# The convolution's last tap written three columns to the left, its tail kept by two copies a round, and two layer norms on one set of statistics

## The chip, the cores and the metric

The kernel runs on one core of a Trainium2 chip. The metric is the device time of one execution in microseconds (us), of which a run takes the median of several. The engines are called as in the profile: PE is TensorE (PEld its weight loads), DVE is VectorE, ACT is ScalarE, POOL is GpSimd, and SP issues the DMAs.

## The reference

Eight sequences of 1024 tokens with 512 features pass a state-space block and a quantised FFN, each with its residual and a layer norm; the FFN norms its own input once more.

```python
xz = x @ W_in + b_in                       # 512 -> 2 x 1024
x_proj, z = split(xz)
x_conv = causal_conv4(x_proj) + conv_b     # depthwise, over the tokens
h = tanh(x_conv[t] @ A + h)                # 16 states, token by token
y = sigmoid(z) * (h @ C.T + Dp * x_conv)
x1 = layernorm(x + y @ W_out + b_out)      # norm 1, eps 1e-5
n  = layernorm(x1) * gamma + beta          # norm 2, eps 1e-5
z  = silu(n @ w1 + b1) @ w2 + b2           # w1, w2: int weights, scales per group of 128
out = layernorm(x1 + x1 + 0.5 * z)         # norm 3 (the FFN's residual, then the block's)
```

## The kernel before

The 1024 tokens are cut into 16 chunks of 64 tokens of all 8 sequences, so a chunk has 512 columns. The program runs 19 rounds. In round r four chunks are in work: `f` = r is projected and convolved, `m` = r - 1 gets its recurrence's read-out, its gate and its output projection, `b` = r - 2 gets norms 1 and 2 and the FFN, `d` = r - 3 is turned back, gets norm 3 and is stored. So rounds 0 and 1 fill, rounds 2 to 15 are nearly alike, and rounds 16 to 18 drain.

The order on every engine is written out by hand; all waits are on semaphores. A round has two parts.

- The start. PE does `x_proj` for eight tiles of 128 channels, between them `h_select`, `turn_back` and the transposes `norm_T`. ACT runs the rest of the recurrence (`h_step`, counts in `CHAIN_IN_B`), `xp_evac` (projection from PSUM to `xp`, behind a head of PAD = 3 columns for each sequence), `ln_apply` of norms 1 and 2, and `nT_evac`. DVE does `residual`, `ln_stats`, `ln_finish`, `ln_shift` and the first CONV_B = 11 steps of the convolution for each tile of a pair (`conv_b`). POOL raises the variances to the power -0.5 (`ln_rstd`).
- The FFN in STEPS = 18 steps. In step s PE computes four groups of `fc1` and four tiles of `fc2` of two steps earlier, with parts of `z_proj` or `out_proj` between them; three PSUM banks go round (`BANK`). ACT reads the first group (`fc1_first`), DVE adds the others (`fc1_group`); the reads of `fc2` are shared (`on_dve`); POOL adds ACT's. The remaining steps of the convolution stand in steps 4 to 8 (`CONV_A`, `conv_in_a`), ahead of `u_proj` after step 8. `h_step` of the next chunk stands from step 9 on.

The convolution works pair by pair: tap 0, taps 1 and 2 into `conv_acc`, then (j = 3) the tail copy, which puts the last three input columns into the head for the next chunk, and then the last tap, in place over the input:

```python
nc.vector.tensor_copy(x[:, :, 0:PAD], x[:, :, T:T + PAD]).then_inc(s_conv, 1)
...
nc.vector.scalar_tensor_tensor(x[:, :, PAD:PAD + T], x[:, :, PAD:PAD + T],
                               col(COL_CW + KC * e + PAD), acc,
                               ALU.mult, ALU.add).then_inc(s_conv, 1)
```

`xc_copy` (ACT) copies the result to `xc`, `u_proj` (PE) reads it from `xp`. Norm 1 is statistics of `xr`, then `ln_apply` from `xr` to `xr`; norm 2 takes its own statistics of the result and writes `nrm`. POOL's `x1_bias` adds half of the fc2 bias to x1 in steps 8 to 11 and leaves `x1b`, to which `residual2` of the next round adds the FFN. Once `x1b` is there, SP loads the next `xr`.

Lines that the rows show: L438 `xp_evac`, L445 `xc_copy`, L450 `ln_apply`, L472 `fc1_first`, L501 `fc2_read`, L506 `u_part_evac`, L691, L696, L700 and L702 the convolution's steps, L721 `ln_shift`, L749 `fc1_group`, L768 `fc2_add`, L787 `gate_v`, L888 `x_bias`, L892 `ln_rstd`, L899 `x1_bias`, L910 POOL's `fc2_add`, L964 the halving of the bias, L1019 `norm_T`, L1070 `fc2`, L1092 `u_proj`, L1114 `h_select`.

## Time and profile before

| | |
|---|---|
| median of 3 runs | 2314.71 us (2314.2 to 2316.74) |
| the profiled execution's own time | 2315.67 us |
| its span, first to last instruction | 2313.9 us |
| PE busy | 2141.3 us (93%) |
| DVE busy | 1893.2 us (82%) |
| ACT busy | 1619.7 us (70%) |
| POOL busy | 1327.3 us (57%) |
| mean granted clock of PE | 0.98 |

Busy times are sums over instructions of one execution; matmuls overlap, so a busy PE is not PE at its peak. A row of a timeline gives the start, the duration, the engine, the line, and, if the engine was idle before it, for how long and what ended that. An engine with busy time to spare can still be the one that others wait for in one stretch.

### The profile page before, as it was taken

The page shows a single profiled execution, that of the slowest core. Times are in us where ns is not written, and L with a number is a line of the kernel's source. Part 1 is how long each engine was busy: PE and PEld are TensorE (multiplying, and loading weights), DVE is VectorE, ACT ScalarE, POOL GpSimd, SP SyncE. Part 2 cuts the span into 40 slices and gives each one's busy share as a digit, 9 for nine tenths or more (in the row PEclk, how much of TensorE's full clock was granted, in tenths as well). Part 3 has the DMA queues.
Part 4 walks back from the last instruction along what each step waited for, and adds up shares of the span by engine and source line. Part 5 has one row for each costly group of instructions (what it writes and reads, how often), then busy time and mean ns, then how long its engine had stood idle before and what let it go on. Part 6 is the DMA issues. An engine that isn't in the chain of part 4 may idle for free.

```text
span 2313.9 us, 32497 instructions
## 1 busy us (share of the span) xinstructions
PE 2141.3 (93%) x10112; PEld 927.3 (40%) x10112; DVE 1893.2 (82%) x3010; ACT 1619.7 (70%) x3217; POOL 1327.3 (57%) x1054
## 2 busy tenths in 40 slices
PE   5889999999999999999999999999999999988966
PEld 2333444434444343444434344443444434334422
DVE  7568798887978889797888979888897888976777
ACT  2566777768777686777768677776877768676565
POOL 0335747476473746747376574747657374674746
PEclk8899999999999999999999999999999999998989
DMA  5410101000000000101000010100000000000000
GB/s 163 136 52 1 37 1 46 10 26 30 19 28 10 28 28 19 37 1 46 10 28 28 19 37 1 46 10 28 28 19 28 10 28 28 19 19 3 35 11 26
DMA packets 14443, 68.43 MB, mean 30 GB/s; under 512 B 1424, under 2 KB 2064, under 8 KB 9024
## 3 DMA queue, kind: packets, MB, share of 16 engines
q1 hardware_dynamic: 14272, 66.36, 8.3%
q8 instruction: 81, 1.33, 0.2%
q14 instruction: 90, 0.74, 0.1%
HBM read 49.58 MB, written 16.78 MB: 29 GB/s over the span
## 4 chain that ended last, share of the span: by engine, by line
PE 70%; DVE 15%; issue 10%; ACT 4%; DMA 1%; POOL 0%; DVEq 0%; ACTq 0%; POOLq 0%; SPq 0%
PE work L973 8%; PE work L974 8%; PE work L975 8%; PE work L1058 7%; PE work L1070 7%; PE work L1059 7%; PE work L1071 7%; DVE ffn_tmp L749 5%; PE acc L973 4%; PE acc L975 3%; PE acc L974 3%; DVE conv_acc L696 3%; DVE zT L768 2%; PE work L1139 2%; PE work L1092 1%
## 5 line engine op out<-in xcount | busy, mean ns | idle before, releaser
L749 DVE SCALAR_TENSOR_TENSOR ffn_tmp<-work,par,ffn_tmp 128x512 f32<-128x512 f32 x768 | 571.9, 745 | 133.6 <-PE work L1059 106.0
L910 POOL TENSOR_TENSOR zT<-zT,tmp 128x512 f32<-128x512 f32 x416 | 541.6, 1311 | 194.9 <-ACT tmp L501 191.5
L768 DVE SCALAR_TENSOR_TENSOR zT<-work,par,zT 128x512 f32<-128x512 f32 x544 | 403.9, 743 | 156.6 <-PE work L1071 156.5
L903 POOL TENSOR_TENSOR f_ring<-ffn_tmp,f_ring 128x512 f16<-128x512 f32 x256 | 310.9, 1214 | 354.6 <-ACT f_ring L486 350.8
L501 ACT ACTIVATE tmp<-work,par 128x512 f32<-128x512 f32 x416 | 284.0, 683 | 300.1 <-PE work L1071 295.2
L1070 PE MATMUL work<-f_ring,q 128*128 128x512 f16 x1024 | 390.1, 381 | 52.9 <-DVE ffn_tmp L749 38.8
L973 PE MATMUL work<-xT_ring,win 128*128 128x512 f16 x1024 | 392.1, 383 | 37.3 <-DVE xT_ring L675 18.4
L1058 PE MATMUL work<-nT,q 128*128 128x512 f16 x1024 | 391.5, 382 | 19.6 <-ACT zT L501 7.8
L974 PE MATMUL work<-xT_ring,win 128*128 128x512 f16 x1024 | 391.5, 382 | 0.0
L975 PE MATMUL work<-xT_ring,win 128*128 128x512 f16 x1024 | 391.1, 382 | 0.0
L1059 PE MATMUL work<-nT,q 128*128 128x512 f16 x1024 | 390.6, 381 | 0.0
L1071 PE MATMUL work<-f_ring,q 128*128 128x512 f16 x1024 | 388.0, 379 | 0.0
L528 ACT ACTIVATE h_sb<-h_sb,u_sb 128x1 f32<-128x1 f32 x1024 | 299.5, 293 | 27.8
L472 ACT ACTIVATE ffn_tmp<-work,par 128x512 f32<-128x512 f32 x256 | 198.3, 775 | 79.4 <-PE work L1059 79.2
L920 POOL TENSOR_TENSOR y_ring<-gy,y_ring 128x512 f16<-128x512 f32 x128 | 149.6, 1169 | 168.7 <-DVE y_ring L801 168.7
L696 DVE SCALAR_TENSOR_TENSOR conv_acc<-xp,par,conv_acc 128x512 f32<-128x512 f32 x256 | 242.8, 978 | 0.0
L1070 PEld LDWEIGHTS work<-f_ring,q 128*128 128x128 f16 x1024 | 99.5, 97 | 265.7 <-DVE ffn_tmp L749 103.8
L973 PE MATMUL acc<-wout,y_ring 128*128 128x512 f16 x512 | 195.1, 381 | 0.6 <-POOL y_ring L920 0.6
L975 PE MATMUL acc<-wout,y_ring 128*128 128x512 f16 x512 | 194.0, 379 | 0.0
L974 PE MATMUL acc<-wout,y_ring 128*128 128x512 f16 x512 | 194.0, 379 | 0.0
L1058 PEld LDWEIGHTS work<-nT,q 128*128 128x128 f16 x1024 | 100.2, 98 | 186.2 <-issue 23.4
L973 PEld LDWEIGHTS work<-xT_ring,win 128*128 128x128 f16 x1024 | 101.4, 99 | 179.3 <-issue 38.8
(84 smaller groups left out, 3026.5 us busy)
## 6 DMA issues: line engine op xcount, KB each, us to landing
conv_acc<-xT_dram SPq DMA_DIRECT2D x32, 512.0 KB, 3.8
xr<-x_dram SPq DMA_DIRECT2D x16, 1024.0 KB, 4.8
out_dram<-x1b SPq DMA_DIRECT2D x15, 1024.0 KB, 3.9
x1b<-q_dram SPq DMA_DIRECT2D x4, 1024.0 KB, 4.8
ffn_tmp<-q_dram SPq DMA_DIRECT2D x4, 1024.0 KB, 4.8
x1b<-win_dram SPq DMA_DIRECT2D x2, 1024.0 KB, 8.2
ffn_tmp<-win_dram SPq DMA_DIRECT2D x2, 1024.0 KB, 6.7
x1b<-wout_dram SPq DMA_DIRECT2D x1, 1024.0 KB, 4.8
```

Source lines behind the costliest of these rows:

```text
L696: nc.vector.scalar_tensor_tensor(acc, x[:, :, j:j + T], col(COL_CW + KC * e + j), acc, ALU.mult, ALU.add).then_inc(s_conv, 1)
L749: nc.vector.scalar_tensor_tensor(fa[:, s % 2, :], bank(c, "fc1", (s, g))[:, :], col(COL_S1 + KD * s + g), fa[:, s % 2, :], ALU.mult, ALU.a ...
L768: nc.vector.scalar_tensor_tensor(zT[:, m, :], src[:, :], scale, zT[:, m, :], ALU.mult, ALU.add).then_inc(s_zd, 1)
L903: nc.gpsimd.tensor_tensor(f_ring[:, s % 3, 1, :], fs[:, s % 2, :], f_ring[:, s % 3, 0, :], ALU.subtract).then_inc(s_flo, 1)
L910: nc.gpsimd.tensor_tensor(zT[:, m, :], zT[:, m, :], tmp[:, m - 2, :], ALU.add).then_inc(s_zp, 1)
L973: nc.tensor.matmul(out, lhs_hi, rhs_hi, start=start, stop=False)
L974: nc.tensor.matmul(out, lhs_hi, rhs_lo, start=False, stop=False)
L975: return nc.tensor.matmul(out, lhs_lo, rhs_hi, start=False, stop=stop)
L1058: nc.tensor.matmul(out, w, nT[:, 0, g, :], start=True, stop=False)
L1059: nc.tensor.matmul(out, w, nT[:, 1, g, :], start=False, stop=True).then_inc(s_p1, 1)
L1070: nc.tensor.matmul(out, w, f_ring[:, k % 3, 0, :], start=True, stop=False)
L1071: nc.tensor.matmul(out, w, f_ring[:, k % 3, 1, :], start=False, stop=True).then_inc(s_p2, 1)
```

## The change

It has two parts.

The convolution: the last tap writes its result at columns 0 to 63 of `xp` instead of 3 to 66, so that the input's last three columns stay where they are. The tail copy drops out of `conv_step`: a pair takes 4 steps a tile, not 5, CONV_B and `CONV_A` are counted anew, and `xc_copy` and `u_proj` read columns 0 to 63. The tails are kept by `keep_tail`, half of the tiles at a time: tiles 0 to 3 in step 10, tiles 4 to 7 at the start of the next round, ahead of `residual`. `xp_evac` waits for it.

The norms: norm 1 leaves mean 0 and variance v / (v + eps), so norm 2 of it is one map of the same `xr`, with the variance v (1 + eps) + eps^2. `ln_finish` writes both variances, one `ln12_rstd` on 8 columns replaces two on 4, and `ln_shift` follows for both. ACT writes norm 2 straight from `xr`, behind tile 3's `xp_evac`. Norm 1 is applied by ACT in steps 8 to 11 (`x1_apply`) and leaves `x1b`; POOL's `x1_bias` is gone. The fc2 bias is now `b2_sc`, one number per partition, added by the first read of each fc2 tile; it is loaded with 4-byte pieces. `CHAIN_IN_B` is in another order.

```diff
@@ -69,12 +69,13 @@
 SEL_W = 2 * P - NS
-CONV_B = 11
-CONV_A = {4: 4, 5: 4, 6: 4, 7: 4, 8: 2}
+CONV_B = 9
+CONV_A = {4: 3, 5: 3, 6: 3, 7: 3, 8: 2}
+STEP_PAD = 10
 STEP_U = 8
...
 CHAIN_A = {9: 4, 10: 6, 11: 6, 12: 6, 13: 6, 14: 5, 15: 6, 16: 4, 17: 6}
-CHAIN_IN_B = (4, 5, 2, 0, 4)
+CHAIN_IN_B = (4, 5, 4, 2, 0)
 GATE_POOL = 4
...
@@ -394,8 +395,11 @@
...
             for dst, src in ((a_sb[:, :, :], a_d), (selu[:, :], selu_d), (selh[:, :, :, :], selh_d),
-                             (ct_raw, ct_d), (ident[:, :], ident_d), (bout[:, :], bout_d), (b2h[:, :], b2_d)):
+                             (ct_raw, ct_d), (ident[:, :], ident_d), (bout[:, :], bout_d)):
                 sp.dma_start(dst, src).then_inc(s_const, 16)
+            sp.dma_start(b2_sc[:, :], b2_d[0:1, :].rearrange("o (k p) -> p (o k)", p=P),
+                         allow_slow_non_contiguous=True).then_inc(s_const, 16)
             def body(R):
...
@@ -435,20 +439,28 @@
...
                     act.wait_ge(s_xc, nth(c - 1, 8, e + 1))
+                    act.wait_ge(s_pad, nth(c - 1, 2, 1 + e // (KE // 2)))
                 nc.scalar.activation(xp[:, e, :, PAD:PAD + T], heads(work[XP_BANK[e]][:, :]), ACT.Identity,
...
             def xc_copy(c, e):
-                act.wait_ge(s_conv, nth(c, 5 * KE, 10 * (e // 2) + 9 + e % 2))
+                act.wait_ge(s_conv, nth(c, 4 * KE, 8 * (e // 2) + 7 + e % 2))
                 if ran(c - 1):
                     act.wait_ge(s_v, nth(c - 1, 8, e + 1))
-                nc.scalar.activation(xc[:, e, :, :], xp[:, e, :, PAD:PAD + T], ACT.Copy).then_inc(s_xc, 1)
+                nc.scalar.activation(xc[:, e, :, :], xp[:, e, :, 0:T], ACT.Copy).then_inc(s_xc, 1)
             def ln_apply(c, n, t, dst, src, done):
...
                                      scale=rstd[:, n, t:t + 1]).then_inc(done, 1)
+            def x1_apply(c, t):
+                if t == 0:
+                    if ran(c - 1):
+                        act.wait_ge(s_out, nth(c - 1, 16, 16))
+                ln_apply(c, 0, t, x1b, xr, s_x1b)
...
@@ -491,15 +503,15 @@
...
                         act.wait_ge(s_zt_ps, nth(c - 1, 4, 4))
-                    dst = zT[:, m, :]
+                    nc.scalar.activation(zT[:, m, :], bank(c, "fc2", (k, m))[:, :], ACT.Identity,
+                                         bias=b2_sc[:, m:m + 1], scale=col(COL_S2 + m)).then_inc(s_za, 1)
                 else:
...
                         act.wait_ge(s_zp, nth(c, N_ZADD, n_zadd(k - 1, m)))
-                    dst = tmp[:, m - 2, :]
-                nc.scalar.activation(dst, bank(c, "fc2", (k, m))[:, :], ACT.Copy,
-                                     scale=col(COL_S2 + KD * k + m)).then_inc(s_za, 1)
+                    nc.scalar.activation(tmp[:, m - 2, :], bank(c, "fc2", (k, m))[:, :], ACT.Copy,
+                                         scale=col(COL_S2 + KD * k + m)).then_inc(s_za, 1)
             def u_part_evac(c):
...
@@ -566,12 +580,9 @@
...
                         xp_evac(R.f, e)
-                    if R.has_b and e == 2:
-                        for t in range(TT):
-                            ln_apply(R.b, 0, t, xr, xr, s_x1)
                     if R.second and e == 7:
                         h3_evac(R.m)
-                    if R.has_b and e == 4:
+                    if R.has_b and e == 3:
                         for t in range(TT):
...
@@ -615,6 +626,8 @@
...
                             fc2_read(R.b, s - LAG, m)
+                    if R.has_b and STEP_X1B <= s < STEP_X1B + TT:
+                        x1_apply(R.b, s - STEP_X1B)
                     if R.has_m and s == 2:
...
@@ -695,30 +708,42 @@
...
                                                    ALU.mult, ALU.add).then_inc(s_conv, 1)
-                elif j == KC - 1:
-                    nc.vector.tensor_copy(x[:, :, 0:PAD], x[:, :, T:T + PAD]).then_inc(s_conv, 1)
                 else:
-                    nc.vector.scalar_tensor_tensor(x[:, :, PAD:PAD + T], x[:, :, PAD:PAD + T],
+                    nc.vector.scalar_tensor_tensor(x[:, :, 0:T], x[:, :, PAD:PAD + T],
                                                    col(COL_CW + KC * e + PAD), acc,
                                                    ALU.mult, ALU.add).then_inc(s_conv, 1)
+            def keep_tail(c, half):
+                e = slice(half * KE // 2, (half + 1) * KE // 2)
+                dve.wait_ge(s_u_ps, nth(c, 1, 1))
+                dve.wait_ge(s_xc, nth(c, 8, (half + 1) * KE // 2))
+                nc.vector.tensor_copy(xp[:, e, :, 0:PAD], xp[:, e, :, T:T + PAD]).then_inc(s_pad, 1)
             def ln_stats(c, n, src, src_sem, t):
                 dve.wait_ge(src_sem, nth(c, 4, t + 1))
-                nc.vector.bn_stats(stats[:, n // 2, t, :], src[:, t, :]).then_inc(s_st[n], 1)
+                nc.vector.bn_stats(stats[:, n, t, :], src[:, t, :]).then_inc(s_st[n], 1)
             def ln_finish(c, n):
...
                     dve.wait_ge(s_st[n], nth(c, 4, t + 1))
-                    nc.vector.bn_aggr(mv[:, n, t, :], stats[:, n // 2, t, :]).then_inc(s_mv[n], 1)
+                    nc.vector.bn_aggr(mv[:, n, t, :], stats[:, n, t, :]).then_inc(s_mv[n], 1)
                 dve.wait_ge(s_mv[n], nth(c, 4, 4))
-                nc.vector.tensor_scalar(veps[:, n, :], mv[:, n, :, 1], EPS, None, ALU.add).then_inc(s_ve[n], 1)
+                if n == 0:
+                    nc.vector.tensor_scalar(veps[:, 1, :], mv[:, 0, :, 1], 1.0 + EPS, EPS * EPS,
+                                            ALU.mult, ALU.add).then_inc(s_ve[0], 1)
+                    nc.vector.tensor_scalar(veps[:, 0, :], mv[:, 0, :, 1], EPS, None, ALU.add).then_inc(s_ve[0], 1)
+                else:
+                    nc.vector.tensor_scalar(veps[:, 2, :], mv[:, 1, :, 1], EPS, None, ALU.add).then_inc(s_ve[1], 1)
             def ln_shift(c, n):
-                dve.wait_ge(s_rs[n], nth(c, 1, 1))
-                nc.vector.scalar_tensor_tensor(nmr[:, n, :], mv[:, n, :, 0], -1.0, rstd[:, n, :],
+                q = n // 2
+                dve.wait_ge(s_rs[q], nth(c, 1, 1))
+                nc.vector.scalar_tensor_tensor(nmr[:, n, :], mv[:, q, :, 0], -1.0, rstd[:, n, :],
                                                ALU.mult, ALU.mult).then_inc(s_nm[n], 1)
...
@@ -804,33 +830,29 @@
...
                         for i in range(2):
-                            conv_step(R.f, n // 5, n % 5, i)
+                            conv_step(R.f, n // 4, n % 4, i)
             def body(R):
+                if R.has_f and R.has_m:
+                    keep_tail(R.m, 1)
                 if R.has_b:
...
                     ln_finish(R.b, 0)
-                if R.has_b:
-                    ln_shift(R.b, 0)
                 conv_b(R, 0, 1)
                 if R.has_b:
-                    for t in range(TT):
-                        ln_stats(R.b, 1, xr, s_x1, t)
-                    ln_finish(R.b, 1)
-                conv_b(R, 1, 2)
-                if R.has_b:
                     ln_shift(R.b, 1)
+                    ln_shift(R.b, 0)
+                conv_b(R, 1, 4)
                 if R.has_m and not R.second:
                     h_parts(R.m)
-                conv_b(R, 2, 3)
-                conv_b(R, 3, 9)
+                conv_b(R, 4, 7)
                 if R.has_b:
...
                         nT_lo(R.b, k)
-                conv_b(R, 9, CONV_B)
+                conv_b(R, 7, CONV_B)
                 if R.has_b:
...
@@ -857,10 +879,12 @@
...
                             if i == (2 if s > 0 else 3):
-                                ln_stats(R.d, 2, x1b, s_r2, s - STEP_R2)
+                                ln_stats(R.d, 1, x1b, s_r2, s - STEP_R2)
                         if R.has_f:
...
                                 conv_step(R.f, pair, j, tile)
+                        if R.has_f and R.has_next and s == STEP_PAD and i == 3:
+                            keep_tail(R.f, 0)
                         if R.has_m and s % 2 == 0 and GATE_POOL <= s // 2 < KE:
...
@@ -887,16 +911,15 @@
...
                 nc.gpsimd.tensor_tensor(xr[:, t, :], xr[:, t, :], bout[:, :], ALU.add).then_inc(s_xb, 1)
-            def ln_rstd(c, n):
-                pool.wait_ge(s_ve[n], nth(c, 1, 1))
-                nc.gpsimd.tensor_tensor(rstd[:, n, :], veps[:, n, :], neg_half[:, :], ALU.pow)\
-                    .then_inc(s_rs[n], 1)
-            def x1_bias(c, t):
-                pool.wait_ge(s_x1, nth(c, 4, t + 1))
-                if ran(c - 1):
-                    pool.wait_ge(s_out, nth(c - 1, 16, 16))
-                nc.gpsimd.tensor_tensor(x1b[:, t, :], xr[:, t, :], b2h[:, :], ALU.add).then_inc(s_x1b, 1)
+            def ln12_rstd(c):
+                pool.wait_ge(s_ve[0], nth(c, 2, 2))
+                nc.gpsimd.tensor_tensor(rstd[:, 0:2, :], veps[:, 0:2, :], neg_half[:, :, :], ALU.pow)\
+                    .then_inc(s_rs[0], 1)
+            def ln3_rstd(c):
+                pool.wait_ge(s_ve[1], nth(c, 1, 1))
+                nc.gpsimd.tensor_tensor(rstd[:, 2, :], veps[:, 2, :], neg_half[:, 0, :], ALU.pow)\
+                    .then_inc(s_rs[1], 1)
             def silu_lo(c, s):
```

Round 2 at its start on DVE, behind the residual and the first statistics, before (`stats` and `mv` are the statistics, `veps` the variances, `nmr` the shifts, `h_hi` and `h_lo` the halves of the states):

```order
L715 BN_AGGR mv<-stats 128x2 x4
L717 TENSOR_SCALAR veps<-mv 128x4
L721 SCALAR_TENSOR_TENSOR nmr<-mv,rstd 128x4
L691 TENSOR_SCALAR conv_acc<-xp,par 128x512 x2
L708 BN_STATS stats<-xr 128x6 x4
L715 BN_AGGR mv<-stats 128x2 x4
L717 TENSOR_SCALAR veps<-mv 128x4
L696 SCALAR_TENSOR_TENSOR conv_acc<-xp,par,conv_acc 128x512 x2
L721 SCALAR_TENSOR_TENSOR nmr<-mv,rstd 128x4
L775 CAST h_hi<-h_sb 128x64
L777 TENSOR_TENSOR h_lo<-h_sb,h_hi 128x64
L696 SCALAR_TENSOR_TENSOR conv_acc<-xp,par,conv_acc 128x512 x2
```

And with the change:

```order
L733 BN_AGGR mv<-stats 128x2 x4
L737 TENSOR_SCALAR veps<-mv 128x4
L739 TENSOR_SCALAR veps<-mv 128x4
L704 TENSOR_SCALAR conv_acc<-xp,par 128x512 x2
L746 SCALAR_TENSOR_TENSOR nmr<-mv,rstd 128x4 x2
L709 SCALAR_TENSOR_TENSOR conv_acc<-xp,par,conv_acc 128x512 x4
L713 SCALAR_TENSOR_TENSOR xp<-xp,par,conv_acc 128x8x64 x2
L801 CAST h_hi<-h_sb 128x64
L803 TENSOR_TENSOR h_lo<-h_sb,h_hi 128x64
L704 TENSOR_SCALAR conv_acc<-xp,par 128x512 x2
```

The second set of statistics and both tail copies are gone, both shifts stand next to each other behind the first convolution step, and `h_hi` stands behind the first pair's last tap.

Steps 4 and 5 on DVE in round 2, before (`ffn_tmp` is an fc1 group's sum, `zT` an fc2 tile's, COPY the tail copy, `xp<-xp,par,conv_acc` the last tap):

```order
L696 SCALAR_TENSOR_TENSOR conv_acc<-xp,par,conv_acc 128x512
L749 SCALAR_TENSOR_TENSOR ffn_tmp<-work,par,ffn_tmp 128x512
L696 SCALAR_TENSOR_TENSOR conv_acc<-xp,par,conv_acc 128x512
L749 SCALAR_TENSOR_TENSOR ffn_tmp<-work,par,ffn_tmp 128x512
L696 SCALAR_TENSOR_TENSOR conv_acc<-xp,par,conv_acc 128x512
L768 SCALAR_TENSOR_TENSOR zT<-work,par,zT 128x512
L700 COPY xp<-xp 128x8x3
L749 SCALAR_TENSOR_TENSOR ffn_tmp<-work,par,ffn_tmp 128x512
L768 SCALAR_TENSOR_TENSOR zT<-work,par,zT 128x512
L700 COPY xp<-xp 128x8x3
L749 SCALAR_TENSOR_TENSOR ffn_tmp<-work,par,ffn_tmp 128x512
L702 SCALAR_TENSOR_TENSOR xp<-xp,par,conv_acc 128x8x64
```

And with the change:

```order
L709 SCALAR_TENSOR_TENSOR conv_acc<-xp,par,conv_acc 128x512
L774 SCALAR_TENSOR_TENSOR ffn_tmp<-work,par,ffn_tmp 128x512
L709 SCALAR_TENSOR_TENSOR conv_acc<-xp,par,conv_acc 128x512
L774 SCALAR_TENSOR_TENSOR ffn_tmp<-work,par,ffn_tmp 128x512
L794 SCALAR_TENSOR_TENSOR zT<-work,par,zT 128x512
L709 SCALAR_TENSOR_TENSOR conv_acc<-xp,par,conv_acc 128x512
L774 SCALAR_TENSOR_TENSOR ffn_tmp<-work,par,ffn_tmp 128x512
L794 SCALAR_TENSOR_TENSOR zT<-work,par,zT 128x512
L713 SCALAR_TENSOR_TENSOR xp<-xp,par,conv_acc 128x8x64
L774 SCALAR_TENSOR_TENSOR ffn_tmp<-work,par,ffn_tmp 128x512
L713 SCALAR_TENSOR_TENSOR xp<-xp,par,conv_acc 128x8x64
L774 SCALAR_TENSOR_TENSOR ffn_tmp<-work,par,ffn_tmp 128x512
```

The two copies are gone, and the fourth convolution operation of step 4 has moved into step 5.

ACT from the end of step 8 on in round 3, before (`tmp` is fc2_read, `conv_acc<-work` the evacuation of bank u, `ffn_tmp<-work,par` fc1_first, `h_sb<-h_sb,u_sb` the recurrence, `gth` the gate):

```order
L501 ACTIVATE tmp<-work,par 128x512 x2
L445 ACTIVATE xc<-xp 128x512
L506 ACTIVATE conv_acc<-work 128x512
L472 ACTIVATE ffn_tmp<-work,par 128x512
L485 ACTIVATE ffn_tmp<-ffn_tmp 128x512
L486 ACTIVATE f_ring<-ffn_tmp 128x512
L522 ACTIVATE h_sb<-h_sb 128x1
L512 ACTIVATE u_sb<-work 128x64
L528 ACTIVATE h_sb<-h_sb,u_sb 128x1 x4
L501 ACTIVATE tmp<-work,par 128x512 x2
L544 ACTIVATE gth<-work,par 128x512
L472 ACTIVATE ffn_tmp<-work,par 128x512
```

And with the change:

```order
L513 ACTIVATE tmp<-work,par 128x512 x2
L455 ACTIVATE x1b<-xr,nmr,rstd 128x512
L450 ACTIVATE xc<-xp 128x512
L518 ACTIVATE conv_acc<-work 128x512
L484 ACTIVATE ffn_tmp<-work,par 128x512
L497 ACTIVATE ffn_tmp<-ffn_tmp 128x512
L498 ACTIVATE f_ring<-ffn_tmp 128x512
L534 ACTIVATE h_sb<-h_sb 128x1
L524 ACTIVATE u_sb<-work 128x64
L540 ACTIVATE h_sb<-h_sb,u_sb 128x1 x4
L513 ACTIVATE tmp<-work,par 128x512 x2
L455 ACTIVATE x1b<-xr,nmr,rstd 128x512
```

An application of norm 1 (`x1b<-xr,nmr,rstd`) stands behind the fc2 reads of each of steps 8 to 11, ahead of the copy of x_conv or of the gate.

## Rows read from the trace of the kernel before

**Rows 1.** section 1 of the page
```profile
PE 2141.3 (93%) x10112; PEld 927.3 (40%) x10112; DVE 1893.2 (82%) x3010; ACT 1619.7 (70%) x3217; POOL 1327.3 (57%) x1054
```

**Rows 2.** timeline of ScalarE, the evacuation of bank u in rounds 2 and 15 (start us, us, engine line op)
```profile
238.68 0.60 ACT L506 ACTIVATE conv_acc<-work 128x512 f32<-128x512 f32 x1 [0.68 <-PE work L1092]
...
2023.01 0.60 ACT L506 ACTIVATE conv_acc<-work 128x512 f32<-128x512 f32 x1 [0.68 <-PE work L1092]
```

**Rows 3.** busy time by stretch: us, PE, PEld, DVE, ACT, POOL busy, PEclk, DMA, GB/s
```profile
1020.00:1055.00 35.00, 31.52 (x137) 12.14 (x136) 34.93 (x51) 23.20 (x38) 27.38 (x22) 1.00 0.08 31
...
1066.00:1090.00 24.00, 24.00 (x115) 10.98 (x115) 16.20 (x24) 18.84 (x44) 17.64 (x16) 1.00 0.15 48
```

**Rows 4.** waits of PE from 204 to 2070 us: in total, times, longest
```profile
PE work L1070 <- DVE ffn_tmp L749: 37.5, 84, 0.9
```

**Rows 5.** timeline of VectorE, steps 5 and 7, and a bare pair
```profile
1035.50 0.55 DVE L700 COPY xp<-xp 128x24 f32<-128x24 f32 x1
1035.96 0.74 DVE L749 SCALAR_TENSOR_TENSOR ffn_tmp<-work,par,ffn_tmp 128x512 f32<-128x512 f32 x1
...
1052.93 0.86 DVE L700 COPY xp<-xp 128x24 f32<-128x24 f32 x1
1053.70 0.74 DVE L749 SCALAR_TENSOR_TENSOR ffn_tmp<-work,par,ffn_tmp 128x512 f32<-128x512 f32 x1
...
1131.33 0.29 DVE L700 COPY xp<-xp 128x24 f32<-128x24 f32 x2
```

**Rows 6.** groups of instructions over the whole run
```profile
L472 ACT ACTIVATE ffn_tmp<-work,par 128x512 f32<-128x512 f32 x256 | 198.3, 775 | 79.4 <-PE work L1059 79.2
...
L700 DVE COPY xp<-xp 128x24 f32<-128x24 f32 x128 | 36.7, 303 | 0.0
...
L501 ACT ACTIVATE zT<-work,par 128x512 f32<-128x512 f32 x48 | 31.2, 686 | 0.6
```

**Rows 7.** timelines of ScalarE and PE, the norm at the start of a round
```profile
1129.81 2.93 ACT L450 ACTIVATE ffn_tmp<-xr,nmr,rstd 128x512 f32<-128x512 f32 x4 [0.71 <-DVE nmr L721]
...
1132.97 1.04 PE L1019 MATMUL work<-ident,ffn_tmp 128*128 128x128 f32 x8
```

**Rows 8.** timelines of VectorE, PE and GpSimd in rounds 16 and 17
```profile
2082.12 0.16 DVE L721 SCALAR_TENSOR_TENSOR nmr<-mv,rstd 128x4 f32<-128x4 f32 x1 [1.13 <-POOL rstd L892]
...
2087.58 0.16 DVE L721 SCALAR_TENSOR_TENSOR nmr<-mv,rstd 128x4 f32<-128x4 f32 x1 [1.12 <-POOL rstd L892]
...
2088.37 0.22 PE L1114 MATMUL work<-h_hi,selh 128*48 128x64 f16 x1 [13.73 <-DVE h_lo L777]
...
2243.07 1.02 POOL L892 TENSOR_TENSOR rstd<-veps,neg_half 128x4 f32<-128x4 f32 x1
...
2264.08 1.27 POOL L899 TENSOR_TENSOR x1b<-xr,b2h 128x512 f32<-128x512 f32 x1
```

**Rows 9.** timeline of ScalarE, first read of a step, round 17
```profile
2254.84 0.78 ACT L472 ACTIVATE ffn_tmp<-work,par 128x512 f32<-128x512 f32 x1
...
2262.44 0.78 ACT L472 ACTIVATE ffn_tmp<-work,par 128x512 f32<-128x512 f32 x1
...
2285.02 0.78 ACT L472 ACTIVATE ffn_tmp<-work,par 128x512 f32<-128x512 f32 x1
```

**Rows 10.** timelines of ScalarE and PE in step 11
```profile
1077.59 0.77 ACT L472 ACTIVATE ffn_tmp<-work,par 128x512 f32<-128x512 f32 x1
...
1078.87 0.38 PE L1070 MATMUL work<-f_ring,q 128*128 128x512 f16 x1
```

**Rows 11.** timelines of VectorE in round 1, GpSimd and PE in round 0
```profile
111.85 1.94 DVE L700 COPY xp<-xp 128x24 f32<-128x24 f32 x2
...
19.59 0.92 POOL L964 TENSOR_SCALAR b2h<-b2h 128x512 f32<-128x512 f32 x1 [18.78 <-DMA b2h<-b_dram]
...
40.83 3.64 PE L1092 MATMUL work<-xp,a_sb 128*32 128x512 f32 x16 [5.60 <-issue]
```

**Rows 12.** busy time by stretch, columns as in rows 3
```profile
2092.00:2104.00 12.00, 9.10 (x34) 4.73 (x33) 6.00 (x9) 6.13 (x9) 0.00 (x0) 0.65 0.00 1
```

47 lines of the change are left out of this document (23 added, 24 removed).

## The prediction

> **What bounds the kernel now.** I read the page's first section first: TensorE (PE) is busy for 2141.3 of 2313.9 us [rows 1], so what is to be had lies in its waits and in its slow clock. The evacuations of the `u` bank come once a round; from round 2 to round 15 they advance from 238.68 to 2023.01 us, 137.3 us a round [rows 2]. So 14 rounds carry both the convolution and the FFN and are nearly alike, and what a round gains counts 14 times. Then I cut one of them into stretches [rows 3]: from 1020 to 1055 (steps 3 to 7) VectorE is busy for 34.93 of 35.00 us while PE has only 31.52 us of work; from 1066 to 1090 (steps 9 to 12) PE is busy throughout, VectorE for 16.20 and ScalarE for 18.84 of 24 us. The list of waits says the same: over 1866 us PE waited 37.5 us for VectorE's sums of fc1 groups, the largest item of the list by far [rows 4]. Thus: in steps 3 to 7 VectorE sets the time, elsewhere in a round PE does. The start of the round, where the norms are, is covered: the first transposes of the norm start at 1132.97 right behind other PE work, with no wait [rows 7]. It is not covered where no projection of a next chunk is left: PE waits 13.73 us in round 16 [rows 8], and about as long in round 17.
>
> **The tail copies.** The change removes four copies a round from the start of the round and four from steps 5 and 7. The first four lie where VectorE has slack and are worth nothing in rounds 2 to 15. The other four are in the VectorE-bound stretch. What one costs there is the distance from its start to that of the next instruction: 0.46 us at 1035.50, 0.77 at 1052.93. The other two met no GpSimd operation; a pair of that kind at the start of the round is busy for 0.29 us and holds the engine for 0.2 [rows 5]. That is 0.46 + 0.77 + 0.2 = 1.4 us in this round. All 128 copies were busy for 36.7 us, 303 ns each with their waits [rows 6], twice a bare one. Low end: the next SBUF operation takes over the wait, and 4 x 0.1 = 0.4 is left; high end 1.4. PE has 3.5 us idle in the stretch, so VectorE stays the bound after the cut and what it sheds should go to PE one for one. The chunks of three steps per FFN step where there were four and two also even out its load. I take 1.3 us: **14 x 1.3 = 18.2 us off**. The last tap itself has the same shape, sources and count; its target moves by 12 bytes a row, which I price at nothing either way.
>
> The two new copies (128x96) go where VectorE has slack: step 10 (PE-bound, 7.8 of 24 us idle) and ahead of the residual. Bounds from rows: 0.1 us, as a copy of a quarter of the size costs, and 0.74 us, a sum over 128x512 [rows 5], plus up to one GpSimd operation of 1.3 us. The cover is PE's work; without it they would cost at most 14 x 2 x 0.74 = 21 us. The evacuations that now wait for them read tails kept long before. By the Trainium skill (VectorE: DVE Perf Modes, section on Mode 2x_2P) an fp32 copy from SBUF to SBUF gives two elements a cycle, so 96 elements would differ from 24 by an estimated 0.04 us; that is near the low end and moves no term.
>
> **Statistics shared.** Gone per round: four statistics and their finish on VectorE, four ScalarE normalisations at the round's start, one GpSimd power, and in steps 8 to 11 four GpSimd additions. Added: four ScalarE normalisations in steps 8 to 11, one tiny operation. In rounds 2 to 15 the start gains nothing but slack, since PE does not wait for it; a possible earlier start of fc1's last group I leave to the range. VectorE's freed 3 us there end in a wait for PE, not in steps 3 to 7.
>
> In rounds 16 and 17 the chain is bare. The second shift came 5.46 us after the first (2082.12 to 2087.58) [rows 8]; now it comes where the first was, later by one tiny operation and by whatever the power costs on 8 elements. On 4 it takes 1.02 us [rows 8]; as an element-wise cost that could double (+1.0), as a fixed cost stay (+0). I take the middle, so 5.46 - 0.1 - 0.5 = 4.9 us, and **9.8 us off** for two rounds; in round 16 `h_parts`, which stood behind the second shift, moves with it. The Trainium skill (GPSIMD Engine Reference, section Elementwise) puts a GpSimd tensor-tensor operation at about 2.6 cycles an element over a fixed dispatch; by that, four more elements are an estimated 0.01 us, and the term would be 10.7 instead of 9.8. The rows speak against reading it so simply: 4 elements of the power take nearly what 512 of an addition take, 1.27 us [rows 8].
>
> In round 17 GpSimd is the bound: two steps take 7.60 us before its additions to x1 (2254.84 to 2262.44), and five take 22.58 with them (to 2285.02) [rows 9], 3.6 more than at 3.80 a step. Without them **3.5 us off**; ScalarE, with about 3.1 us of work a step, can carry the 0.73 us more.
>
> **What ScalarE takes over.** One normalisation takes 0.73 us of the engine (four in 2.93) [rows 7]. PE-bound steps last 6.05 or 6.4 us and ScalarE idles 5.2 us in 24, 1.3 a step: it holds. But it comes late. In step 10 it read the first group of step 11 at 1077.59, with no wait ahead of it; with 0.73 more it starts at 1078.32 and ends at 1079.10, while PE wants that bank again at 1078.87 [rows 10]. That is 0.2 to 0.3 us of wait there, and 0.05 to 0.1 each in steps 10 and 12: I take 0.4 a round, bounds 0 and 4 x 0.73 = 2.9: **14 x 0.4 = 5.6 us on**. The first reads of fc2 now carry a bias: from 686 ns (form with a scale alone) to 775 (scale and bias) [rows 6], 0.09 us in a place where PE already waits for ScalarE: **16 x 0.1 = 1.6 us on**. GpSimd gets easier in steps 8 to 11; it is waited for there by nobody.
>
> **Filling.** In round 1 VectorE works against GpSimd's weight conversion: a pair of copies took 1.94 us [rows 11], and PE has nothing left but to wait for the end of the convolution. **2.0 us off**, low end 0.3. The bias vector is now loaded in 4-byte pieces; the constants had landed by 19.6 us and PE first needs them at 40.8 [rows 11]: 21 us of cover, nothing. If a piecewise load outlasted that, its excess would be added once.
>
> **Sum**: 18.2 + 9.8 + 3.5 + 2.0 - 5.6 - 1.6 = 26.3 us off. The profiled execution took 2315.67 us, 0.96 above the median of the runs, so 2289.4 for it and **2288.4** against the median; rounds 2 to 15 should take 136.3 us.
>
> **Rivals.**
> A, the forecast, 2288: chance 0.60.
> B, the copies' waits stay with VectorE: the next SBUF operation meets the same GpSimd operation. Then 14 x 0.4 = 5.6 us instead of 18.2: 2301. For it: a dear copy is a bare one and a wait. Against: behind each dear copy came a sum from PSUM of 0.74 us that shows no such wait [rows 5], and PE stood still for it. 0.18.
> C, more comes back: copies 1.4 a round, no loss to late ScalarE, and in round 16 PE keeps its clock. Behind the 13.7 us wait it was granted 0.65 of full speed over 12 us, part at 1.2 and part at 2.4 GHz [rows 12]: 12 x 0.35 = 4.2 us of work undone. 2288.4 - 1.4 - 5.6 - 4.2 = 2277, and some us less if round 17 does the same and fc1 starts earlier each round. For it: the wait shrinks by 5 us. Against: some 8 us of it stay. 0.15.
> D, slower: in steps 8 to 11 each new normalisation delays PE by all of its 0.73 us. Then 2.9 instead of 0.4 a round, 35 us more, **2324**. It decides from the point where ScalarE has less than 0.73 us idle a step; rows 3 show 1.3. 0.04.
> The rest, 0.03, is no change: about half of D together with B.
>
> Measurement of this kernel can tell about 0.2%, 4.6 us. A, B and C are faster: 0.93; same 0.03; slower 0.04. The range is 2272 to 2304: A and B lie in it, and C down to 5 us below its own figure; the doubling of the power (1 us), the low value of round 1 and a ScalarE loss of 1 us a round (8 us) all stay inside.
>
> **What would show it.** Right: rounds 2 to 15 a good 1 us shorter; VectorE still nearly full in steps 3 to 7, PE's waits for its fc1 sums down by about 1 us a round; a new PE wait under 0.5 us near step 11 on ScalarE; PE's waits in rounds 16 and 17 5 us shorter; steps of 3.8 us throughout round 17. Wrong: the last tap or the other convolution steps dearer than 0.73 us where no GpSimd operation runs; idle VectorE in steps 3 to 7; ScalarE without idle time in steps 9 to 11; a wait of VectorE at either tail copy; an early PE wait on the constants.

## The result and the profile after

The changed kernel takes **2302.33 us** (median of 4 runs) beside 2314.45 for the kernel before on the same chip: ratio 0.9945, 95% interval 0.9927 to 0.9962. It is 12.1 us faster, where 26.3 were forecast. The profiled execution took 2303.29 us with a span of 2301.5, so 12.4 us less than the profiled one of before.

ScalarE's evacuations of bank `u` cut this into three parts, as in [rows 2]. Timeline of ScalarE, changed kernel:

```profile
238.02 0.60 ACT L518 ACTIVATE conv_acc<-work 128x512 f32<-128x512 f32 x1
...
2021.16 0.60 ACT L518 ACTIVATE conv_acc<-work 128x512 f32<-128x512 f32 x1
```

Up to the first of them 0.66 us were gained. From there to the second, 13 rounds, 1784.33 us became 1783.14: 137.26 a round became 137.16, **0.1 us instead of 0.8**. From the second to the end of the span 290.89 us became 280.34: 10.55 gained.

Busy time by stretch in the same two places as [rows 3], each 1 us earlier as the round is (columns as there):

```profile
1019.00:1054.00 35.00, 31.82 (x138) 12.26 (x137) 33.33 (x48) 23.36 (x39) 27.10 (x22) 1.00 0.08 31
1065.00:1089.00 24.00, 23.92 (x114) 10.79 (x114) 16.18 (x25) 20.49 (x47) 12.48 (x12) 1.00 0.19 66
```

VectorE did shed 1.6 us (34.93 to 33.33), but PE does only 0.3 us more work in the same time. VectorE now has idle time in steps 3 to 7, which the prediction named as a sign that it is wrong, and PE still waits for its sums. PE's waits for VectorE's sums of the FFN, from 204 to 2070 us in the kernel before (one line beside [rows 4], fc2's) and from 204 to 2060 us in the changed one (in total, times, longest):

```profile
PE work L1058 <- DVE zT L768: 7.5, 13, 0.6
...
PE work L1089 <- DVE ffn_tmp L774: 29.7, 57, 0.9
PE work L1077 <- DVE ffn_tmp L774: 10.5, 28, 0.5
```

So 37.5 + 7.5 = 45.0 us became 29.7 + 10.5 = 40.2.

One such wait closely, in the timelines of all engines, step 6 to 7:

```profile
1044.08 1.26 POOL L933 TENSOR_TENSOR zT<-zT,tmp 128x512 f32<-128x512 f32 x1 [0.83 <-ACT tmp L513]
1044.12 1.77 DVE L709 SCALAR_TENSOR_TENSOR conv_acc<-xp,par,conv_acc 128x512 f32<-128x512 f32 x1
...
1045.82 0.74 DVE L774 SCALAR_TENSOR_TENSOR ffn_tmp<-work,par,ffn_tmp 128x512 f32<-128x512 f32 x1
...
1046.70 0.38 PE L1089 MATMUL work<-f_ring,q 128*128 128x512 f16 x1 [0.76 <-DVE ffn_tmp L774]
...
1047.33 0.75 DVE L794 SCALAR_TENSOR_TENSOR zT<-work,par,zT 128x512 f32<-128x512 f32 x1 [0.78 <-PE work L1090]
```

A tap starts 0.04 us behind a GpSimd addition to zT and holds VectorE for 1.77 us, where a bare one takes 0.74 (a bare one is one that meets no GpSimd operation). The fc1 sum behind it comes late, PE waits 0.76 us for its bank; and right after that VectorE waits 0.78 us for PE. Two engines that wait for each other in turn: neither is full.

To see where in a round time goes, the starts of ScalarE's first read of each fc1 group (one a step; L472 before, L484 after) were taken from the timelines and averaged over 11 rounds. The distance to the next step, us (the rest, steps 0, 1, 3, 13 and 14, differs by 0.02 at most in sum):

| kernel | step 2 | 4 | 5 | 6 | 7 | 8 | sum 4 to 8 | 9 to 12 | 15 to next 0 | round |
|---|---|---|---|---|---|---|---|---|---|---|
| before | 5.72 | 7.22 | 8.13 | 6.80 | 8.00 | 8.11 | 38.26 | 26.78 | 38.16 | 137.26 |
| changed | 5.91 | 7.23 | 8.01 | 6.32 | 8.28 | 8.01 | 37.85 | 27.03 | 38.03 | 137.16 |

So of a steady round 0.41 us came from steps 4 to 8 and 0.13 from the start; 0.19 went in step 2 and 0.25 in steps 9 to 12. The first new tail copy meets nothing, the second meets GpSimd in every steady round, which the prediction also named as a sign against it. Timeline of VectorE:

```profile
1075.70 0.20 DVE L722 COPY xp<-xp 128x96 f32<-128x96 f32 x1
...
1115.98 1.27 DVE L722 COPY xp<-xp 128x96 f32<-128x96 f32 x1
```

Rounds 16 and 17, timelines of GpSimd and PE, beside [rows 8]:

```profile
2079.54 1.65 POOL L916 TENSOR_TENSOR rstd<-veps,neg_half 128x8 f32<-128x8 f32 x1 [3.77 <-DVE veps L739]
...
2082.07 0.22 PE L1133 MATMUL work<-h_hi,selh 128*48 128x64 f16 x1 [9.03 <-DVE h_lo L803]
...
2208.11 1.11 PE L1038 MATMUL work<-ident,ffn_tmp 128*128 128x128 f32 x4 [5.04 <-ACT ffn_tmp L455]
```

The wait in round 16 fell from 13.73 to 9.03 us, the one in round 17 from 9.81 to 5.04, although the power takes 1.65 us on 8 elements instead of 1.02 on 4. Behind the wait in round 16 PE's granted clock is as low as before; the window lies as far behind the end of the wait as the one of [rows 12], with its columns:

```profile
2085.70:2097.70 12.00, 9.13 (x35) 4.81 (x34) 6.02 (x9) 6.13 (x9) 0.00 (x0) 0.65 0.00 0
```

But round 17 doesn't run in steps of 3.8 us. Its ScalarE timeline:

```profile
2256.38 0.77 ACT L484 ACTIVATE ffn_tmp<-work,par 128x512 f32<-128x512 f32 x1
...
2259.71 0.69 ACT L513 ACTIVATE tmp<-work,par 128x512 f32<-128x512 f32 x1 [0.75 <-PE work L1090]
2260.29 0.80 ACT L455 ACTIVATE x1b<-xr,nmr,rstd 128x512 f32<-128x512 f32 x1
2261.00 0.77 ACT L484 ACTIVATE ffn_tmp<-work,par 128x512 f32<-128x512 f32 x1
```

This step, with a normalisation to x1, takes 4.62 us. ScalarE waits 0.75 us in it for PE, and only then come its last fc2 read, the normalisation and, right behind it, the first read of the next step. The four such steps take 4.49, 4.27, 4.62 and 4.26 us.

### The profile page after: what moved, and what is told of

Its sections match the earlier page's. It is cut to its first block, busy times and chain, and to the rows that moved or that the text cites. A ratio compares the mean times of both kernels' runs of the same rounds, so it can differ in the third digit from the quotient of the medians.

```text
span 2301.5 us, 32111 instructions
## 1 busy us (share of the span) xinstructions
PE 2144.6 (93%) x10112; PEld 930.7 (40%) x10112; DVE 1828.0 (79%) x2784; ACT 1615.5 (70%) x3217; POOL 1221.7 (53%) x973
## 4 chain that ended last, share of the span: by engine, by line
PE 68%; DVE 14%; issue 10%; ACT 5%; POOL 2%; DMA 1%; DVEq 0%; ACTq 0%; POOLq 0%; SPq 0%
PE work L992 8%; PE work L993 8%; PE work L994 7%; PE work L1089 7%; PE work L1077 7%; PE work L1078 7%; PE work L1090 7%; DVE ffn_tmp L774 5%; PE acc L992 4%; PE acc L994 3%; PE acc L993 3%; DVE conv_acc L709 2%; PE work L1158 2%; DVE xT_ring L688 2%; PE work L1111 1%
## 5 line engine op out<-in xcount | busy, mean ns | idle before, releaser
L933 POOL TENSOR_TENSOR zT<-zT,tmp 128x512 f32<-128x512 f32 x416 | 530.0, 1281 | 209.3 <-ACT tmp L513 205.7
L484 ACT ACTIVATE ffn_tmp<-work,par 128x512 f32<-128x512 f32 x256 | 198.0, 773 | 89.5 <-PE work L1078 89.5
L709 DVE SCALAR_TENSOR_TENSOR conv_acc<-xp,par,conv_acc 128x512 f32<-128x512 f32 x256 | 238.0, 964 | 0.0
```

The lines of the kernel that those rows point to most:

```text
L933: nc.gpsimd.tensor_tensor(zT[:, m, :], zT[:, m, :], tmp[:, m - 2, :], ALU.add).then_inc(s_zp, 1)
```

## The experiments

Two questions: which part of the change does what, and why 1.6 us shed by VectorE gave PE so little. Theories: *throughput* (the prediction's: VectorE's work sets the time of steps 3 to 7), *local lateness* (single operations that meet a GpSimd operation just ahead of a sum; what is saved elsewhere is lost to VectorE's own waits), and *ScalarE ate the gain*. Steps in us, as in the table above. The kernels ran on three chips, where the kernel before took 2314.62 to 2315.53 us, and each ratio is to the kernel before on the same chip:

| kernel | median | ratio to before, 95% | 2 | 4 | 5 | 6 | 7 | 8 | sum 4 to 8 | 9 to 12 | 15 to 0 | round |
|---|---|---|---|---|---|---|---|---|---|---|---|---|
| conv_only | 2324.46 | 1.0029 to 1.0057 | 5.73 | 7.22 | 8.01 | 6.32 | 8.28 | 8.00 | 37.83 | 26.79 | 39.18 | 137.80 |
| norm_only | 2307.75 | 0.9961 to 0.9984 | 5.91 | 7.22 | 8.13 | 6.80 | 8.00 | 8.12 | 38.27 | 27.04 | 38.04 | 137.55 |
| tails_back | 2307.42 | 0.9954 to 0.9979 | 5.91 | 7.22 | 8.16 | 6.32 | 8.28 | 8.01 | 37.99 | 27.04 | 38.07 | 137.32 |
| taps_where_before | 2300.30 | 0.9925 to 0.9950 | 5.91 | 7.22 | 7.66 | 6.71 | 8.01 | 8.11 | 37.71 | 27.03 | 38.04 | 137.00 |
| act_relief | 2296.01 | 0.9904 to 0.9931 | 5.72 | 7.22 | 8.01 | 6.32 | 8.28 | 8.00 | 37.83 | 26.78 | 38.03 | 136.71 |
| conv_only_copy_moved | 2309.07 | 0.9962 to 0.9983 | 5.73 | 7.23 | 8.01 | 6.32 | 8.28 | 8.01 | 37.85 | 26.78 | 38.11 | 136.80 |
| late_place | 2315.28 | 0.9992 to 1.0010 | 5.91 | 6.07 | 7.90 | 7.54 | 6.44 | 10.72 | 38.67 | 27.03 | 38.03 | 137.99 |
| place_odd_even | 2308.84 | 0.9968 to 0.9986 | 5.90 | 6.07 | 8.83 | 6.54 | 7.42 | 9.51 | 38.37 | 27.03 | 38.02 | 137.66 |
| place_b10 | 2276.69 | 0.9823 to 0.9850 | 5.91 | 6.07 | 7.90 | 6.07 | 6.86 | 8.65 | 35.55 | 27.04 | 38.03 | 135.32 |
| pool_small | 2248.19 | 0.9695 to 0.9722 | 5.91 | 6.64 | 6.67 | 6.07 | 6.66 | 8.00 | 34.04 | 27.03 | 38.04 | 133.34 |
| place_fine | 2254.60 | 0.9719 to 0.9745 | 5.91 | 6.07 | 6.83 | 6.07 | 6.85 | 8.38 | 34.20 | 27.04 | 38.06 | 133.55 |
| place_b11 | 2244.23 | 0.9680 to 0.9705 | 5.91 | 6.07 | 6.56 | 6.07 | 6.86 | 8.00 | 33.56 | 27.04 | 38.07 | 132.89 |

(Step 0 is 5.53 us in place_b10 and 5.07 or 5.08 elsewhere.)

### conv_only and norm_only: one part of the change each

```diff
 # conv_only: the kernel before, with
-CONV_B = 11
-CONV_A = {4: 4, 5: 4, 6: 4, 7: 4, 8: 2}
+CONV_B = 9
+CONV_A = {4: 3, 5: 3, 6: 3, 7: 3, 8: 2}
+STEP_PAD = 10
...
+                if R.has_f and R.has_m:
+                    keep_tail(R.m, 1)
 # norm_only: the changed kernel with all of that taken back
```

> Before plus the convolution's part alone: last tap three columns further left, two tail copies a round, and the counts 3, 3, 3, 3, 2; the norms, the additions to x1 on GpSimd and the fc2 bias as before. Local lateness (PE in steps 3 to 7 waits for single convolution operations that stand ahead of an fc1 sum and meet a GpSimd operation, so a copy taken out moves the wait and leaves VectorE idle): 0.3 to 0.6 us a round, so 4 to 8 us off before plus 2 us for the filling, 2304 to 2309. Throughput of VectorE (the prediction's reading): 18 + 2 us off, 2294. ScalarE ate the gain (the copies are worth 1.3 us a round and the new normalisations in steps 8 to 11 cost it again): also 2294, since ScalarE's new work isn't here.

> The changed kernel with the convolution of before (eight tail copies a round, counts 4, 4, 4, 4, 2). Local lateness: rounds 2 to 15 cost 0.1 to 0.4 us a round for ScalarE's late reads (2 to 6 us on), rounds 16 and 17 give 10 to 11 us: 2305 to 2310. ScalarE ate the gain: 1.2 us a round on, 2320. Prediction's reading: 9.8 + 3.5 off, 7.2 on: 2308.

norm_only came out as expected (2307.75). conv_only did not, for any theory: it is *slower* than before, by 0.3 to 0.6%. Steps 4 to 8 gain the same 0.4 us as in the whole change, but the stretch from step 15 to the next step 0 loses 1.02. The parts don't add: 9.3 us lost and 7.4 won alone, 12 won together. Timeline of conv_only, VectorE, ScalarE and PE at the start of a round:

```profile
1121.49 1.28 DVE L712 COPY xp<-xp 128x96 f32<-128x96 f32 x1
...
1129.86 2.93 ACT L453 ACTIVATE xr<-xr,nmr,rstd 128x512 f32<-128x512 f32 x4 [1.44 <-DVE nmr L729]
...
1132.70 0.67 ACT L441 ACTIVATE xp<-work,par 128x512 f32<-128x512 f32 x1
1133.42 0.39 PE L985 MATMUL work<-xT_ring,win 128*128 128x512 f16 x1 [0.54 <-ACT xp L441]
```

The second tail copy meets a GpSimd operation, takes 1.28 us and stands ahead of the first residual sum. The norm chain moves back by as much, ScalarE's four normalisations with it, and behind them on ScalarE's queue the evacuation for which PE then waits. In the changed kernel the copy takes as long (1.27 us) and costs nothing: the stretch takes 38.03 us with it and 38.04 without it (norm_only). That ScalarE's four normalisations, which are no longer there, are what makes the difference is argued; no run puts them back alone. That the copy is the cause in conv_only was a reading until it was moved:

```diff
                     ln_finish(R.b, 0)
+                if R.has_f and R.has_m:
+                    keep_tail(R.m, 1)
```

> The kernel with the convolution's part alone, its copy of the second four tails moved from ahead of the first residual sum to behind the end of the first norm's statistics, where VectorE waits 1.13 us for the power. In the kernel it is taken from, the copy held VectorE for 1.28 us (it met GpSimd's addition), the norm chain and ScalarE's normalisations came 1.4 us later, and PE waited for an evacuation of xp: step 15 to the next step 0 took 39.18 us against 38.16 before. If that copy is the cause: 38.1 to 38.2 again, 136.8 us a round, 13 to 15 us faster than conv_only, 2308 to 2312. If the last tap's or another part's place is the cause: 39 us stay, and 2324.

38.11 us and 136.80 a round, 2309.07: it was that copy. Its own timeline:

```profile
1122.08 0.22 DVE L712 COPY xp<-xp 128x96 f32<-128x96 f32 x1
...
1123.50 2.93 ACT L453 ACTIVATE xr<-xr,nmr,rstd 128x512 f32<-128x512 f32 x4 [0.24 <-DVE nmr L729]
```

### tails_back and taps_where_before: what the copies are worth

```diff
 # tails_back
+                if j == KC - 1 and pair >= 2:
...
+                    nc.vector.tensor_copy(scr[:, e - 4], x[:, :, T:T + PAD]).then_inc(s_tb, 1)
 # taps_where_before
-CONV_A = {4: 3, 5: 3, 6: 3, 7: 3, 8: 2}
+CONV_A = {4: 4, 5: 2, 6: 4, 7: 2, 8: 2}
...
+CONV_AT = {4: (0, 1, 2, 3, 4), 5: (0, 0, 0, 1, 2), 6: (0, 1, 2, 3, 4), 7: (0, 1, 2, 2, 2), 8: (0, 1, 1, 2, 2)}
```

> The changed kernel with four more copies a round, the tails of the last four tiles into a scratch tile just ahead of their last taps in steps 5 and 7, where before had them (14 rounds; in round 1 as well). Local lateness: 0.2 to 0.5 us a round, 3 to 7 us above the changed kernel. Throughput of VectorE: 1.3 us a round and 1 in round 1, 18 to 20 us above it, 2321.

> The changed kernel with every tap in the step and behind the sum where the kernel before had it (4, 2, 4, 2, 2 taps in steps 4 to 8), so that in these steps the copies alone are gone. From the start of step 4 to that of step 9 a steady round takes 38.26 us before and 37.85 with the change. If a copy's wait is taken over by its neighbours, this kernel takes 37.6 to 38.3 there, and stays within 6 us of the changed kernel. If the copies are worth 1.3 us a round and the spread 3, 3, 3, 3, 2 costs it again, 36.9 to 37.1, 10 to 13 us faster than the changed kernel.

`CONV_AT` says how many taps of a step lie ahead of each of its four products, and last how many there are.

Four copies put back cost 0.16 us a round. The medians lie 5.1 us apart, the spans of the profiled executions 3.1: 2.1 up to round 2, 2.1 in the 13 rounds and 1.1 back behind them. VectorE timeline of tails_back in step 5:

```profile
1039.84 0.78 DVE L713 COPY scr<-xp 128x24 f32<-128x24 f32 x1
1040.54 0.74 DVE L719 SCALAR_TENSOR_TENSOR xp<-xp,par,conv_acc 128x512 f32<-128x512 f32 x1
```

In the changed kernel the tap in that place takes 1.38 us and here 0.74: copy and tap share one wait for GpSimd, which falls on whichever comes first. Over steps 4 to 8 (means of 13 rounds) tails_back spends 1.28 us on the copies and 14.02 on the taps, the changed kernel 14.64 on the taps: half of what the copies show is waiting that a tap takes over.

With the taps left where before had them, so that only the copies go, 0.55 us of 38.26 is gained (norm_only, with the copies, takes 38.27, so the norms have no part in it). Here no tap takes a wait over: they are busy for 15.25 us in the kernel before and 15.27 without the copies. From its start to the next start the kernel before gives 0.46 + 0.08 us to the copies of step 5 and 0.77 + 0.08 to those of step 7. The first two gave nearly their price: step 5 fell from 8.13 to 7.66, step 6 by 0.09. Those of step 7 gave nothing (8.00 and 8.01). Timeline of VectorE in the kernel before, behind the dear copy of [rows 5]:

```profile
1053.70 0.74 DVE L749 SCALAR_TENSOR_TENSOR ffn_tmp<-work,par,ffn_tmp 128x512 f32<-128x512 f32 x1
1054.36 0.16 DVE L700 COPY xp<-xp 128x24 f32<-128x24 f32 x1
1054.44 0.73 DVE L787 SCALAR_TENSOR_TENSOR gy<-xc,par,work 128x512 f32<-128x512 f32 x1
1055.64 0.75 DVE L768 SCALAR_TENSOR_TENSOR zT<-work,par,zT 128x512 f32<-128x512 f32 x1 [0.46 <-PE work L1071]
```

And the same place in taps_where_before:

```profile
1051.69 0.75 DVE L817 SCALAR_TENSOR_TENSOR gy<-xc,par,work 128x512 f32<-128x512 f32 x1 [0.22 <-PE work L1162]
1053.25 0.75 DVE L798 SCALAR_TENSOR_TENSOR zT<-work,par,zT 128x512 f32<-128x512 f32 x1 [0.81 <-PE work L1094]
```

VectorE waited for PE right behind these copies already, 0.46 us, and without them it waits 0.22 + 0.81. They delayed nothing that PE needed.

The spread 3, 3, 3, 3, 2, which the prediction took for an improvement, costs 0.14 of the 0.55: step 6 gains 0.39 and step 8 0.10, while steps 5 and 7, now with three taps instead of two, lose 0.35 and 0.27.

### act_relief: what ScalarE took over

```diff
-                    nc.scalar.activation(zT[:, m, :], bank(c, "fc2", (k, m))[:, :], ACT.Identity,
-                                         bias=b2_sc[:, m:m + 1], scale=col(COL_S2 + m)).then_inc(s_za, 1)
+                    nc.scalar.activation(zT[:, m, :], bank(c, "fc2", (k, m))[:, :], ACT.Copy,
+                                         scale=col(COL_S2 + m)).then_inc(s_za, 1)
 # and x1b[:, t, 0:8], xr[:, t, 0:8] in x1_apply
```

> The changed kernel without the bias in ScalarE's three first reads of fc2, and with ScalarE's four normalisations to x1 in steps 8 to 11 on 8 of 512 columns (both leave work out). What ScalarE took over costs 0.44 us a steady round if the lengths of the steps are read rightly (0.19 in step 2, 0.25 in steps 9 to 12), so 6 us, and 1.5 to 3 us in round 17: 2293 to 2295. If ScalarE ate what the copies freed: 1.2 us a round, 18 in all: 2284.

This kernel leaves out the bias in ScalarE's reads and all but 8 columns of each normalisation to x1. Its time, 2296.01, is 1 us above the forecast. 0.45 us a round, where 0.44 was expected: 0.19 in step 2, 0.25 in steps 9 to 12. From the last evacuation of `u` to the end 277.79 us pass instead of 280.34: 2.55 us is what ScalarE's new work costs in the last rounds, 1.65 of it in steps 7 to 13 of round 17. The 13 rounds give 5.94, and up to the first of them 0.89 is lost: 5.94 + 2.55 - 0.89 = 7.60, the distance of the spans. So ScalarE cost something in a steady round, but no more than the prediction gave it, and did not eat the copies' gain.

### late_place and place_odd_even: the same work, other places

```diff
-    return [(q // 8, q // 2 % 4, q % 2) for q in range(a + (n * i + 3) // 4, a + (n * (i + 1) + 3) // 4)]
+    b = (0, 0, 0, n // 2, n)
+    return [(q // 8, q // 2 % 4, q % 2) for q in range(a + b[i], a + b[i + 1])]
```

place_odd_even takes `b` from a table: (0, 0, 0, 1, 3) in steps 4 and 6, (0, 0, 1, 2, 3) in 5 and 7, (0, 1, 1, 2, 2) in 8.

> The changed kernel with the same 14 convolution operations in the same steps 4 to 8, placed later within each step: none behind the sums 0 and 1 of a step, one behind sum 2, the rest behind sum 3, where ScalarE has the next group and three products pass before VectorE is due again (now one each stands behind sums 0, 1 and 2). VectorE's work is the same. Throughput of VectorE: no change, 2302 within 4 us. Local lateness: PE's waits for fc1 sums in steps 4 to 8 fall by half or more, 1.5 to 3.5 us a round, 20 to 50 us faster than the changed kernel: 2252 to 2282.

> The changed kernel with the same operations in the same steps, placed by step: in steps 4 and 6 one behind sum 2 and two behind sum 3, in steps 5 and 7 (a read of ch follows at their end) one each behind sums 1, 2 and 3, step 8 as in the changed kernel. In the kernel that placed them late everywhere step 4 fell from 7.23 to 6.07 us and step 7 from 8.28 to 6.44, while steps 6 and 8 rose, PE waiting for the read of ch and the last taps. Local lateness: step 4 at 6.1, steps 5 and 7 at 7 to 8, 6 at 6.1 to 7, 8 at 8.0: 1.5 to 3.5 us a round less, 2252 to 2282. Throughput of VectorE: within 4 us of the changed kernel.

Both forecasts of a gain failed: 13 and 6.5 us slower than the changed kernel. Yet they speak against throughput as well, which asked for no change within 4 us. Step 4 went from 7.23 to 6.07 us, step 7 to 6.44: there PE waits for nothing. The time came back elsewhere, as other waits. Timeline of PE, late_place, steps 5 and 6:

```profile
1038.48 0.39 PE L1078 MATMUL work<-nT,q 128*128 128x512 f16 x1 [1.05 <-DVE zT L795]
1045.13 0.39 PE L1078 MATMUL work<-nT,q 128*128 128x512 f16 x1 [1.29 <-DVE gy L814]
```

Taps at the end of a step delay the first read of fc2 in the next, and the read of `ch` (the product with C, which `gate_v` reads) at the end of an odd step; in step 8 PE waited 1.48 us (mean of 11 rounds) for the last taps, ahead of the `u` product. So a place has to be found for each tap. That there is too little room for 14 of them is a reading; no run tried every order.

### place_b10, place_fine, place_b11: fewer taps in the steps, each in its place

```diff
 # place_b10
-CONV_B = 9
-CONV_A = {4: 3, 5: 3, 6: 3, 7: 3, 8: 2}
+CONV_B = 10
+CONV_A = {4: 3, 5: 2, 6: 3, 7: 2, 8: 2}
+CONV_AT = {4: (0, 0, 0, 1, 3), 5: (0, 0, 0, 1, 2), 6: (0, 0, 0, 1, 3), 7: (0, 0, 0, 1, 2), 8: (0, 1, 1, 2, 2)}
 # place_fine and place_b11: besides
-                    if R.has_d and s == STEP_R2 + TT:
-                        ln_shift(R.d, 2)
+                        if R.has_d and s == STEP_R2 + TT and i == 2:
+                            ln_shift(R.d, 2)
-                conv_b(R, 4, 7)
+                conv_b(R, 4, 8)
-                conv_b(R, 7, CONV_B)
+                conv_b(R, 8, 10)
...
+                conv_b(R, 10, CONV_B)
```

> As the last, with two taps more at the start of the round (CONV_B 10), where VectorE waits for PE, and counts 3, 2, 3, 2, 2 in steps 4 to 8; in steps 5 and 7 one behind sum 2 and one behind sum 3. Steps 4 to 7 near PE's own 6.07 and 6.44 us each, step 8 at 8.0: 33.5 where the changed kernel takes 37.85, if the start of the round has room: 4 us a round less, 60 in all, 2240 to 2255. If the start has no room, its 38.03 us grow by up to 1.5 and half of the gain is left.

> place_b10 (135.3 us a round) with four operations moved on VectorE's queue: the third norm's shift ahead of the taps of step 4 (it stood behind one that met GpSimd, and the next sum of fc2 was 1.06 us late in step 5), the taps of step 8 behind sums 1 and 2 instead of 0 and 1, and one pair of taps of the start into VectorE's wait for the first transposed norm. Local lateness: step 5 from 7.90 to 7.0 to 7.4, step 8 from 8.65 to 8.0 to 8.3, step 0 from 5.53 to 5.1: 1.0 to 2.0 us a round, 2250 to 2263. If lateness only moves on to the next read: within 5 us of 2277.

> As place_fine, with the two taps of step 8 also at the start of the round (CONV_B 11), so that step 8 holds none and the u product waits for none. Step 8 at 7.6 to 8.0; a pair of taps more ahead of the first fc1 sum costs 0 to 1.4 us in step 0: 2240 to 2265, on either side of place_fine.

place_fine has (0, 0, 1, 2, 2) in step 8, place_b11 no step 8 and `CONV_B` 11.

place_b10 gained 1.84 us a round, half of what was hoped, and its trace showed why. Timeline of VectorE, end of step 4:

```profile
1021.00 1.76 DVE L717 SCALAR_TENSOR_TENSOR xp<-xp,par,conv_acc 128x512 f32<-128x512 f32 x1
1022.68 1.22 DVE L750 SCALAR_TENSOR_TENSOR nmr<-mv,rstd 128x4 f32<-128x4 f32 x1
1023.83 0.74 DVE L798 SCALAR_TENSOR_TENSOR zT<-work,par,zT 128x512 f32<-128x512 f32 x1
```

The shift of the third norm, four elements a partition, holds the queue for 1.22 us behind a tap of 1.76, and PE waits 1.06 for the read behind it. Moved ahead of the taps, with step 8's taps one sum later and one pair of the start in an idle gap, it gives place_fine (step 5 from 7.90 to 6.83, step 0 back to 5.07). place_b11 has no tap left in step 8: **2244.23 us, 3.1% under before and 58 us under the changed kernel**, with the same instructions.

How much of this is place? place_b11 also moved four of the 14 taps out of steps 5, 7 and 8, and from the start of step 4 to that of step 9 VectorE is busy for 29.65 us instead of 34.18 (means of 13 rounds): by itself it doesn't tell place from amount. place_fine beside place_b10 does: the same operations in the same steps, another order, and 1.77 us less a round (135.32 and 133.55), 22 us in all. So does step 4, with three taps each: 7.23 us in the changed kernel, 6.07 in late_place, which has them behind the last two sums.

Of place_b11's waits in 1800 us PE has none left for an fc1 sum; the list in full:

```profile
PE work L997 <- DVE xT_ring L692: 8.2, 12, 0.7
PE work L1082 <- ACT zT L510: 7.1, 13, 0.6
PE work L1094 <- ACT tmp L517: 4.8, 13, 0.8
```

And steps 3 to 7 of one round, to compare with 31.82 and 33.33 above (columns as there):

```profile
991.00:1026.00 35.00, 34.38 (x154) 14.39 (x154) 32.38 (x50) 27.23 (x46) 29.15 (x23) 1.00 0.08 31
```

### pool_small: what a tap waits for

```diff
+                w = slice(0, 8 if 2 <= k <= 6 else TOK)
-                nc.gpsimd.tensor_tensor(zT[:, m, :], zT[:, m, :], tmp[:, m - 2, :], ALU.add).then_inc(s_zp, 1)
+                nc.gpsimd.tensor_tensor(zT[:, m, w], zT[:, m, w], tmp[:, m - 2, w], ALU.add).then_inc(s_zp, 1)
 # likewise silu_lo (steps 4 to 8), gate (e 2, 3), y_lo (e 3, 4)
```

> The changed kernel with GpSimd's operations of steps 4 to 8 (residue of silu, additions to zT, gate, residue of y) on 8 of 512 columns; this leaves work out. If a convolution operation's wait for a GpSimd operation is what makes single fc1 sums late, PE's waits of 2.9 us a round in steps 4 to 7 (0.87, 0.80, 0, 1.23) fall below 1, and steps 4 to 8 take 34 to 36 us instead of 37.85: 25 to 50 us faster than the changed kernel. If their place in the step alone does it, step 4 stays at 7.2 and step 7 above 8, and no more than 10 us is gained.

This kernel leaves work out: GpSimd's operations of these steps run on 8 of 512 columns. It is 54 us faster than the changed kernel, a little more than the 25 to 50 of the forecast, with steps 4 to 8 in 34.04; PE's waits for fc1 sums, 40.2 us in the changed kernel, are down to 4.1. The taps stand where the changed kernel has them. The one that took 1.77 us, in pool_small:

```profile
1018.25 0.74 DVE L709 SCALAR_TENSOR_TENSOR conv_acc<-xp,par,conv_acc 128x512 f32<-128x512 f32 x1
```

PE's list of waits in the changed kernel has none for GpSimd, so it isn't GpSimd's own results that came sooner. The late sums have two conditions, and either alone can be removed: a tap that meets GpSimd (pool_small), and its place just ahead of a sum that PE needs soon (late_place and place_fine, where PE has no wait for an fc1 sum in steps 4 to 7, with taps that meet GpSimd as before).

## Why the prediction was right and wrong

The direction and the range were right, the size was not: 12.1 us for 26.3. Term by term:

- **Tail copies in steps 5 and 7: 1.3 us a round predicted, 0.41 measured** (0.55 for the copies alone, 0.14 back for the new spread). This is the step that failed, 14 x 0.9 = 12.5 of the 14 us missed. It took the distance from a copy to the next start as its price and said that "what it sheds should go to PE one for one", since VectorE was busy for 34.93 of 35 us. The runs put this in its place: step 5's copies gave 0.47 of their 0.54 us and step 6 0.09, but step 7's gave nothing of their 0.85, because VectorE waited for PE right behind them (taps_where_before). The window of 35 us ended at 1055.00, and this wait of 0.46 us began behind it, at 1055.18. And busy time that contains waits for GpSimd is no measure of a full engine: what was freed ended in VectorE's own waits for PE, and its idle time in steps 4 to 8 went from 2.15 us to 3.66.
- **Rival B** said 0.4 a round and 2301, near the 0.41 and 2302.33, but by another way: the next SBUF operation takes the waits over. With the taps where before had them none does (15.25 and 15.27 us); with the new spread a tap takes over 0.62 of 1.28 us (tails_back). That its figure came out is in part luck. The argument against it, that the sums behind dear copies show no wait, looked at the wrong neighbour: these read one operand from PSUM, and it is the *taps* that wait. The Trainium skill (SBUF — State Buffer, section on the two separate sides) has this: VectorE contends with GpSimd over a shared port pair when both of its inputs lie in SBUF, or when it runs in a mode that uses two ports. The traces agree: in steady rounds the taps that read SBUF twice take 0.73 to 1.78 us in the changed kernel and 0.74 or 0.75 in steps 5 to 7 of pool_small, while the fc1 sums take 0.73 to 0.75 in both; copies, from SBUF to SBUF, take 0.16 to 0.87 us in the kernel before. In which mode a copy runs no run shows.
- **Rival C's clock** did not come: over 12 us behind the wait in round 16 PE was granted 0.65, as before.
- **New statistics chain, 4.9 a round in rounds 16 and 17: right**, 4.70 and 4.77 (the wait of round 17 was 9.81 us, though, and not "about as long" as the 13.73 of round 16). The power went from 1.02 to 1.65 us for four more elements, near the middle that was taken. The estimate from the Trainium skill (GPSIMD Engine Reference, section Elementwise), 0.01 us, doesn't hold for the power.
- **Round 17, 3.5 predicted, 1.3 measured.** From the first read of step 7 to that of step 14, the stretch of [rows 9], 30.18 us became 28.88. The sentence "ScalarE, with about 3.1 us of work a step, can carry the 0.73 us more" failed: 3.1 + 0.7 is 3.8, just the length of a step, and it left out that ScalarE waits for PE in each step ahead of the normalisation; steps took 4.3 to 4.6 us. Without the normalisations (act_relief) the stretch takes 27.23: GpSimd's additions were worth 2.95, and ScalarE's took 1.65 back.
- **ScalarE in steps 8 to 11: 0.4 predicted, 0.25 measured**; act_relief shows it. Mechanism right, size a little off: the time in step 11 in which PE starts nothing grew from 0.15 to 0.37 us (means of 13 rounds), near the 0.2 to 0.3 that was named for it.
- **First fc2 reads with a bias: 0.1 predicted, 0.19 measured.** Three reads of 0.09 us more each come one after another, and the term counted one; that this is why is argued, not shown.
- **Start of the round: nothing predicted, 0.13 gained**, little beside the spread of this stretch from round to round (below). But the second tail copy, priced at nothing, costs 1.02 a round in a kernel without the norms' part (conv_only). The prediction named PE's work as its cover; that alone doesn't cover it.
- **Filling: 2.0 predicted, 0.66 measured.** Round 1 gained 2.10 (from 86.78 to 84.68 us between evacuations); the next stretch lost 1.35 (107.37 to 108.72), the first 0.09. Why it lost is open: among the ten kernels with steady rounds of 136.7 to 138.0 us that stretch varies from 107.2 to 109.6 without an order that any theory here gives.
- The prediction's 136.3 us for a steady round doesn't follow from its own terms either, which give 137.3 - 0.8 = 136.5.

The time lies 1.7 us inside the upper end of the range, which was drawn to hold rival B's 2301. With 0.41 + 0.13 - 0.19 - 0.25 = 0.10 us a round the sum for a steady round closes against the evacuations' 0.09.

## What to carry to other kernels

An engine that is 99% busy in a profile need not be the bound if its busy time holds waits for another engine: look whether it idles anywhere in that stretch and whether its single operations vary in length (0.73 to 1.78 us here). Price a removed operation by what follows it: a neighbour that will take its wait over (0.62 of 1.28 us in tails_back), or a wait for the other engine right behind it (0.85 us that gave nothing in step 7). And let the window run past the end of the stretch: the wait that told it stood 0.2 us behind its edge. Where two engines hand each other small buffers in turn, the order of work on the queue can be worth more than its amount: four operations fewer in steps 4 to 8 gave 0.4 us a round, another order of the same operations in the same steps 1.8 (place_b10 to place_fine), and both kinds of move together, four taps out of these steps and the rest in better places, 4.3 (place_b11). And parts of a change are not additive: a copy that is free with one of them can cost 1 us a round without it, so try each part alone.

## What the runs showed of the hardware

- A GpSimd power takes 1.65 us on 128x8 and 1.02 on 128x4: 0.16 us an element of a partition, where an addition of 512 elements takes 1.27.
- Of a copy and a tap in sequence that meet the same GpSimd operation, the first takes the wait: 0.78 and 0.74 us in tails_back, 1.38 for the tap alone in the changed kernel.
- An operation on four elements (nmr, 0.16 us bare) held VectorE for 1.22 us beside GpSimd's gate: small operations pay the same wait.
- In every kernel here each step of the steady rounds repeats with a standard deviation of 0.03 us at most; the stretch from step 15 to the next step 0 varies more, by 0.05 to 0.25 us. So a table of steps resolves 0.1 us in the steps, where the runs' medians vary by 2 us.
- PE's granted clock behind a wait of 9.03 us was as low as behind one of 13.73: 0.65 over 12 us.
